# Routing constants loaded during self-attention, the first expert tile's rows selected on TensorE, and a reordered gather and scatter

**Trace summary.** The page is one execution under the profiler, slowest core; times in us unless marked ns, Lnnn a source line. Parts: engine busy times, 40 slices in busy tenths (PEclk is TensorE's granted clock), DMA queues, the critical chain, the costliest instruction groups (busy, mean ns, idle before and its releaser), DMA issues. The chain is left out here.

```text
span 1257.5 us, 17162 instructions
## 1 busy us (share of the span) xinstructions
PE 1138.7 (91%) x5961; PEld 712.0 (57%) x5961; DVE 976.9 (78%) x689; ACT 823.3 (65%) x932; POOL 183.9 (15%) x169
## 2 busy tenths in 40 slices
PE   5699999999999999999999999875978329999997
PEld 3355555555555555555555555324853318887776
DVE  4488988989888898889889888985223356888887
ACT  3177777777777777777777777725342216777776
POOL 2010100101101101111101100015100011343233
PEclk9899999999999999999999999997988559999999
DMA  7844344343343442443433434164620747899982
GB/s 224 192 118 121 83 111 104 92 123 93 99 125 80 112 123 70 124 110 82 125 97 95 115 78 101 34 212 77 150 52 1 289 173 244 351 358 343 346 334 86
DMA packets 73064, 183.83 MB, mean 146 GB/s; under 512 B 13851, under 2 KB 14875, under 8 KB 64238
## 3 DMA queue, kind: packets, MB, share of 16 engines
q1 hardware_dynamic: 69232, 172.77, 46.2%
q0 software_dynamic: 3792, 10.55, 3.2%
HBM read 101.32 MB, written 5.41 MB: 85 GB/s over the span
## 5 line engine op out<-in xcount | busy, mean ns | idle before, releaser
L520 DVE TENSOR_TENSOR den_acc<-den_acc,probs 128x2048 f32<-128x2048 f32 x192 | 456.0, 2375 | 96.5 <-ACT probs L399 89.8
L399 ACT ACTIVATE probs<-psum 128x1024 f32<-128x1024 f32 x384 | 382.2, 1027 | 191.2 <-PE psum L301 179.5
L301 PE MATMUL psum<-wide,k_stack 128*128 128x512 f32 x1024 | 338.8, 414 | 17.1 <-DMA wide<-qh 10.6
L301 PEld LDWEIGHTS psum<-wide,k_stack 128*128 128x128 f32 x1024 | 173.2, 190 | 177.0 <-issue 105.6
L338 PE MATMUL psum<-probs,v 128*32 128x512 f32 x1536 | 191.1, 600 | 0.0
L170 POOL TENSOR_TENSOR ctx_l<-ctx_raw,ctx_h 128x512 fp32r<-128x512 f32 x48 | 80.4, 1678 | 631.1 <-ACT ctx_h L403 631.1
L1606 DVE TENSOR_TENSOR wsplit_l<-w,wsplit_h 128x2048 fp32r<-128x2048 f32 x68 | 154.6, 2286 | 8.4 <-ACT wsplit_h L1602 7.8
L520 DVE TENSOR_TENSOR den_acc<-den_acc,x 128x2048 f32<-128x2048 f32 x64 | 153.0, 2390 | 0.1
L1602 ACT CAST wsplit_h<-w 128x2048 fp32r<-128x2048 f32 x68 | 129.8, 1912 | 16.7 <-PE psum L1923 16.7
L399 ACT ACTIVATE x<-psum 128x1024 f32<-128x1024 f32 x128 | 126.2, 1025 | 0.2 <-PE psum L301 0.2
L284 PE MATMUL psum<-wv_h,ctx_h 128*128 128x512 f32 x192 | 77.0, 401 | 12.7 <-DVE wv_l L480 12.5
(11 more groups left out here) (229 smaller groups left out, 1407.1 us busy)
## 6 DMA issues: line engine op xcount, KB each, us to landing
w<-in_w SPq DMA_DIRECT2D x68, 1024.0 KB, 6.5
k_stack<-k_split SPq DMA_DIRECT2D x512, 128.0 KB, 2.7
ctx_raw<-in_ctxT SPq DMA_DIRECT2D x16, 768.0 KB, 4.8
wide<-qh SPq DMA_DIRECT2D x8, 256.0 KB, 6.2
q_stack_s<-qh_s SPq DMA_DIRECT2D x8, 256.0 KB, 4.0
x_in<-in_x SPq DMA_DIRECT2D x1, 1024.0 KB, 10.7
wq<-in_Wq SPq DMA_DIRECT2D x1, 1024.0 KB, 11.5
wide<-ql SPq DMA_DIRECT2D x4, 256.0 KB, 5.6
```

The source lines that it names most:

```text
L301: last = pe.matmul(sbank(j), ks[:, g, j, c * P:c * P + P], qs[:, j, g, :], start=True, stop=True)
L399: act.activation(pr[i % RING][:, 2 * pair:2 * pair + 2, :], ps[:, pair * 1024:pair * 1024 + 1024], ACT.Exp).then_inc((ea_done, eb_done)[pa ...
L520: dve.tensor_tensor(dacc[:, g, :, :], dacc[:, g, :, :], pr[i % RING][:, :, :], ALU.add).then_inc(den_added, 1)
```

**Timings so far.**

| | us |
|---|---|
| median of 3 runs | 1258.57 |
| profiled execution, its own time | 1259.11 |
| span of its trace | 1257.5 |
| PE busy over the span | 1138.7 (91%) |
| DVE busy over the span | 976.9 (78%) |
| ACT busy over the span | 823.3 (65%) |
| POOL busy over the span | 183.9 (15%) |
| first instruction of the routing block | 979.81 from the start |
| first instruction of the expert block | 1022.95 from the start |

**Task.**

```python
logits = jnp.einsum('bsd,de->bse', x, gate_w) + gate_b
topk_s, topk_i = jax.lax.top_k(softmax(logits), 2)
onehot = jax.nn.one_hot(topk_i, n_exp)
wf = einsum('bske,bsk->bse', onehot, topk_s).reshape(-1, n_exp)
out = zeros_like(xf)
for i in range(n_exp):                     # 8 experts, 512 -> 2048 -> 512
    wi = wf[:, i:i+1]
    h = relu(xf * wi @ w1[i] + b1[i])
    y = h @ w2[i] + b2[i]
    out = where(wi > 0, y, out)            # a later expert overwrites
return x + out
```

**Modification.** Three things. The eight routing constants are loaded at the start of the self-attention block, into tiles that live on. In the routing block a 0/1 matrix with the slot's weight in place of the 1 (`chosen`) multiplies the normalised rows that are still in SBUF, so TensorE gives the first tile's rows already weighted and turned; the first gather, scale and turn are gone, and the first biases are loaded in the routing block. In the expert loop the gathers for the next tile stand at the head of a pass, and the wait for the scatter stands behind them, just ahead of the next scatter. The first split of weight chunk 2 moves from the routing block to the expert block.

```diff
 # self_attention, block.sync
                 sp.dma_start(limit[:, :], d["limit"].partition_broadcast(P)).then_inc(causal_in, 16)
+                sp.dma_start(s.gw[:, :, :], d["gate_w"].rearrange("(k p) e -> p k e", p=P)).then_inc(s.routing_in, 16)
+                sp.dma_start(s.gb[:, :], d["gate_b"].partition_broadcast(P)).then_inc(s.routing_in, 16)
+                sp.dma_start(s.tri[:, :], d["tri"]).then_inc(s.routing_in, 16)
...
                 stack_q(sp, 0)
 # feed_forward
+        def keep(dve, it):
+            turned = bank(ps, 6).rearrange("p (k n) -> p k n", n=P)
+            dve.wait_ge(xg_made, it + 1)
+            dve.tensor_copy(xg[0][:, :, :], turned).then_inc(xgh_kept, 1)
+            dve.wait_ge(xgh_kept, it + 1)
+            dve.tensor_tensor(xg[1][:, :, :], turned, xg[0][:, :, :].bitcast(F32), ALU.subtract)\
+               .then_inc(xgl_kept, 1)
 # routing block, block.sync
                     for i in range(HC):
                         sp.dma_start(raw[i][:, :, :], d["w12"][E - 1, i, :, :, :]).then_inc(w_in[i], 16)
-                    sp.dma_start(gw[:, :, :], d["gate_w"].rearrange("(k p) e -> p k e", p=P)).then_inc(loaded, 16)
...
                     sp.dma_start(x_d.rearrange("(t p) c -> p t c", p=P), x[:, :, :]).then_inc(rows_out, 16)
 # routing block, block.tensor
-                    pe.wait_ge(loaded, 128)
+                    pe.wait_ge(s.routing_in, 128)
...
+                    pe.wait_ge(chosen_done, NT)
+                    for k in range(NC):
+                        for t in range(NT):
+                            last = pe.matmul(ps[:, 6 * 512 + k * P:6 * 512 + k * P + P], xn[:, t, k * P:k * P + P],
+                                             chosen[:, t, :], start=(t == 0), stop=(t == NT - 1))
+                    last.then_inc(xg_made, 1)
 # routing block, block.gpsimd
+                    pool.wait_ge(bias_out, 64)
+                    load_biases(pool, b1_d[:, E - 1, :], b2_d[:, E - 1, :])
 # routing block, block.vector
+                    for t in range(NT):
+                        dve.tensor_scalar(chosen[:, t, :], iota[:, :], place[:, t:t + 1], what[:, t, 1, 0:1],
+                                          ALU.is_equal, ALU.mult).then_inc(chosen_done, 1)
...
-                    low(dve, 0, 2)
+                    keep(dve, 0)
                     dve.wait_ge(slots_made, 1)
 # expert block, block.gpsimd
-                    pool.indirect_dma_start(xr[:, :], **at(xn_d, 0)).then_inc(rows_in, 16)
-                    pool.wait_ge(bias_out, 64)
-                    load_biases(b1_d[:, E - 1, :], b2_d[:, E - 1, :])
                     with pool.Fori(0, tiles(pool)) as it:
                         pool.tensor_copy(read_now[:, 1:2], read_at[:, bass.ds(it, 1)]).then_inc(place_now, 1)
-                        pool.tensor_copy(write_now[:, :], write_at[:, bass.ds(it, 1)]).then_inc(place_now, 1)
-                        pool.wait_ge(scaled, it + 2)
+                        pool.wait_ge(scaled, it + 1)
...
+                        pool.indirect_dma_start(xr[:, :], **at(xn_d, 0)).then_inc(rows_in, 16)
                         pool.indirect_dma_start(res[:, :], **at(x_d, 1)).then_inc(before_in, 16)
-                        pool.indirect_dma_start(xr[:, :], **at(xn_d, 0)).then_inc(rows_in, 16)
...
+                        pool.wait_ge(out_done, it * 16 + 16)
+                        pool.tensor_copy(write_now[:, :], write_at[:, bass.ds(it, 1)]).then_inc(write_set, 1)
+                        pool.wait_ge(write_set, it + 1)
+                        pool.wait_ge(y_done, it + 2)
...
                         pool.indirect_dma_start(out, bass.IndirectOffsetOnAxis(ap=write_now[:, 0:1], axis=0), y[:, :],
                                                 None, bounds_check=T - 1, oob_is_err=False).then_inc(out_done, 16)
-                        pool.wait_ge(out_done, it * 16 + 16)
 # expert block, block.vector
-                    keep(0)
+                    low(dve, 0, 2)
                     low(dve, 0, 3)
```

More of the change, by code:

```diff
@@ L1018, in _ @@
                 sp.dma_start(limit[:, :], d["limit"].partition_broadcast(P)).then_inc(causal_in, 16)
+                sp.dma_start(s.gw[:, :, :], d["gate_w"].rearrange("(k p) e -> p k e", p=P)).then_inc(s.routing_in, 16)
+                sp.dma_start(s.gb[:, :], d["gate_b"].partition_broadcast(P)).then_inc(s.routing_in, 16)
+                sp.dma_start(s.tri[:, :], d["tri"]).then_inc(s.routing_in, 16)
+                sp.dma_start(s.iota[:, :], d["iota_m"].partition_broadcast(P)).then_inc(s.routing_in, 16)
+                sp.dma_start(s.tok[:, :], d["token"]).then_inc(s.routing_in, 16)
+                sp.dma_start(s.marks[:, :], d["marks"].partition_broadcast(P)).then_inc(s.routing_in, 16)
+                sp.dma_start(s.iota8[:, :], d["iota"][0:E].partition_broadcast(P)).then_inc(s.routing_in, 16)
+                sp.dma_start(s.iotaT[:, :], d["iota"][0:T // P + E].partition_broadcast(P)).then_inc(s.routing_in, 16)
                 stack_q(sp, 0)
@@ L1580, in feed_forward @@
         weight = sb("slot_weight", [P, TILES])
-        w1 = [sb(f"w1_{i}", [P, NC, 512]) for i in range(HC)]
+        w1 = [nc.alloc_sbuf_tensor_at(f"w1_{i}", [P, NC, 512], F32, offset=s.wide_at + 4 * i * NC * 512)
+              for i in range(HC)]
         w2 = [sb(f"w2_{i}", [P, 4, C]) for i in range(HC)]
         brow, pick = sb("bias_rows", [P, HID + C], F32R), sb("pick_rows", [P, P], F32R)
-        loaded, table_done, slots_done, rows_out = [sem(n) for n in ("r_loaded", "table_done", "slots_done", "rows_out")]
+        table_done, slots_done, rows_out = [sem(n) for n in ("table_done", "slots_done", "rows_out")]
         xn_d, x_d = [nc.dram_tensor(n, (T, C), F32).ap() for n in ("xn_d", "x2_d")]
@@ L1607, in low, with load_biases @@
                               ALU.subtract).then_inc(wl_done, 1)
+        xg = [sb(f"xg_{i}", [P, NC, P], F32R) for i in "hl"]
+        xg_made, xgh_kept, xgl_kept = [sem(n) for n in ("xg_made", "xgh_kept", "xgl_kept")]
+        def keep(dve, it):
[5 more added lines that the diff above has]
+               .then_inc(xgl_kept, 1)
+        b_in = sem("b_in")
+        def load_biases(pool, b1_src, b2_src):
+            pool.dma_start(brow[0:2, 0:HID].bitcast(F32), b1_src).then_inc(b_in, 16)
+            pool.dma_start(brow[0:2, HID:].bitcast(F32), b2_src).then_inc(b_in, 16)
         def chunk(e, i):
@@ L1620, in feed_forward @@
             pos, place, span = rb("pos", [P, NT]), rb("place", [P, NT]), rb("span", [P, NT])
-            iota, tok, marks = rb("iota", [P, P]), rb("token", [P, NT]), rb("marks", [P, TILES + 1])
+            iota, tok, marks = s.iota, s.tok, s.marks
             past = rb("past", [P, NT, TILES + 1])
-            put = rb("put", [P, NT, P])
+            put, chosen = rb("put", [P, NT, P]), rb("chosen", [P, NT, P])
             what = rb("what", [P, NT, 2, TILES])
             empty = rb("empty", [P, TILES])
-            gw, gb = rb("gate_w", [P, NC, E]), rb("gate_b", [P, E])
-            tri, iota8, iotaT = rb("tri", [P, P]), rb("iota8", [P, E]), rb("iotaT", [P, TILES])
+            gw, gb, tri, iota8, iotaT = s.gw, s.gb, s.tri, s.iota8, s.iotaT
             A = [rb(f"route{i}", [P, NT, E]) for i in range(12)]
@@ L1636, in feed_forward @@
             tabf = rb("tabf", [P, TILES + 1])
-            step, lg_made, shifted, exped, rank_made, oh_ready, put_done, slots_made, cleared = \
+            step, lg_made, shifted, exped, rank_made, oh_ready, put_done, slots_made, cleared, chosen_done = \
                 [rc.enter_context(nc.semaphore(n)) for n in ("r_step", "lg_made", "shifted", "exped", "rank_made",
-                                                             "oh_ready", "put_done", "slots_made", "r_cleared")]
+                                                             "oh_ready", "put_done", "slots_made", "r_cleared",
+                                                             "chosen_done")]
             def row(t):
@@ L1795, in _ @@
                                            ALU.subtract))
-                    for i, value in enumerate((tok, wt)):
-                        then(dve.tensor_tensor(what[:, :, i, :], past[:, :, 0:TILES],
-                                               value[:, :].unsqueeze(2).broadcast_to([P, NT, TILES]), ALU.mult))
+                    then(dve.tensor_tensor(what[:, :, 1, :], past[:, :, 0:TILES],
+                                           wt[:, :].unsqueeze(2).broadcast_to([P, NT, TILES]), ALU.mult))
+                    for t in range(NT):
+                        dve.tensor_scalar(chosen[:, t, :], iota[:, :], place[:, t:t + 1], what[:, t, 1, 0:1],
+                                          ALU.is_equal, ALU.mult).then_inc(chosen_done, 1)
+                    then(dve.tensor_tensor(what[:, :, 0, :], past[:, :, 0:TILES],
+                                           tok[:, :].unsqueeze(2).broadcast_to([P, NT, TILES]), ALU.mult))
                     for t in range(NT):
```

(56 more changed lines are left out.)

7 lines of the change are left out of this document (removed).

**After the run.** Run time went down by 1.7%.

The changed kernel takes 1237.52 us (median of 4 runs, 1236.46 to 1239.43) against 1258.47 us before on the same chip: 20.95 us less, ratio 0.9833 with a 95% interval of 0.9808 to 0.9857. The span of the profiled execution falls from 1257.5 to 1237.6 us.

What follows compares the result with a forecast made beforehand. From 980 us to the first expert product a serial chain at half clock was taken as the bound, after it a nearly full TensorE. Gains 9.5 + 5.5 + 1 + 2.5 = 18.5 us gave 1240 us, range 1234 to 1246.

Steps and rivals of the forecast that it cites:

- The constants: Routing block: gate matmuls, with constants already there, start at about 989.1 instead of 998.63; the routing chain moves 9.5 us forward.
- The first tile from SBUF: Slot matrices to first expert product: 16.7 us, mostly the gather, become about 11.2 us; gain 5.5 us.
- The clock: First expert product: if the clock has risen by then, it is 1 to 2 us shorter; 1 us taken.
- The loop: Expert loop: with the gather ahead of the scatter's wait, later tiles fall from 26.6 to about 25.8 us; 2.5 us taken.
- The end: Tail of the kernel, last y to landed scatter: stays as it was.
- The way to end slower: Expert loop: TensorE loses the weight loads' lead, tiles wait for weights; eight tiles 2.7 us longer, 1262 us; slower 0.02.

**Why the prediction was right, and where it was not.**

Forecast were 1240 us, in a range of 1234 to 1246; measured were 1237.52. The main cause of the gain is that the gate matmuls no longer wait for routing constants queued behind 4 MB of weights: moved alone, those eight loads took the kernel before from 1259.22 to 1249.55 us, 9.67 us of a gain of 20.95. The time came out close partly by luck: the loop gave 3.1 us more than forecast, and the end took back 2.1 us that were forecast as nothing. The stretches below are compared between one profiled execution of each kernel, 1257.5 and 1237.6 us long.

**The constants: 9.5 us forecast, 9.55 measured** from the start of the routing block to the slot lists (35.81 to 26.26 us; with the constants alone moved, 26.71). That it was the place in the queue was shown by another kernel: with the constants in the routing block but ahead of the weights, the gate matmuls started 6.9 us after VectorE's first memset, against 15.8 before. The last two constants had also stood behind a 1 MB store of x, whose share was not separated. By the Trainium skill (DMA: Bandwidth & Descriptors, Queues, rings and completion order) descriptors of one queue are consumed in ring order on each DMA engine; the traces agree, with 15.8 us behind the weights and 6.9 ahead of them.

**The first tile from SBUF: 5.5 us forecast, 6.20 measured** (16.69 to 10.49 us). The terms of the sum already make 11.3 us without the change of block that was to be in its 11.2. It came out shorter because the slot matmuls (0.97 us) were put ahead of VectorE's two copies (1.41 us), while the two ran beside each other, and because the new matmuls took 6.71 us where 7.0 were taken from the gate's rows. This part was read from traces; no kernel with it alone was run.

**The clock: 1 us forecast, 1.42 measured** from the first product to the first y (28.94 to 27.52 us). The condition, that the clock has risen by then, held only in part: the granted clock was 0.50 (1.2 GHz) up to 1017 us, 1.00 (2.4 GHz) from 1018 to 1020.6, and 0.50 again from 1021 to 1024, after 1.55 us in which TensorE stood idle. So the first product's twelve matmuls took 4.34 us in place of 4.92. In three other profiled executions with the same code for the first tile (the changed kernel with the constants ahead of the weights, with the scatter's wait back, and with the split held behind the add) the clock stayed at 1.00 across the same gap. There the stretch lasted 25.85 to 25.93 us, the one ahead of it 9.01 to 9.11 and not 10.49, and in the first of the three the twelve matmuls took 2.76 us. So the stretch is 3.0 us shorter than before where the clock has risen and stays, and the profiled execution of the changed kernel, the slowest of its four (1239.43 us), shows less than half of that.

**The loop: 2.5 us forecast, 5.62 measured, and this is the step that failed.** It said that TensorE waits because the gather of the next tile's rows stands behind the wait for the scatter, that a tile costs 25.8 us without such waits, and that 2.5 us of them could be had. In these terms, the seven tiles had cost 3.5 us more than 25.8 each, and all of it went, 1.0 us more than was taken; and a tile then cost 25.50 us, which is 2.1 us over seven tiles that the sum did not hold.

The cause of the waits was told by half. Before, the rows were asked for behind the wait for the scatter and, besides that, as the second of two gathers, behind that of the rows for the residual. With these two lines exchanged in the kernel before, and the scatter's wait left where it was, TensorE's waits went from 3.5 us to none, the seven intervals from 184.12 to 179.86 us, and the kernel from 1256.74 to 1251.79 us. With the wait for the scatter put back in the changed kernel, where the rows are asked for first, the seven intervals grew by only 0.9 us in the profiled execution. So the order of the gathers is enough to end the waits. Whether the place ahead of the scatter's wait is enough too was not run; an estimate from the changed kernel says yes, as even its second gather lands 15.3 to 18.5 us behind y, and ScalarE takes the rows up at 21.1.

The lower price of a tile is TensorE's pace. The 96 matmuls of a tile that use split weights take 22.26 us together in the changed kernel, and 22.50 in the kernel before with only the gathers exchanged, where no tile waits either; the tiles are 25.50 and 25.72 us. In the kernel with the constants loaded early and the tiles of the expert block at their new addresses, but the gathers and the first tile as before, neighbouring matmuls start 0.2292 us apart, against 0.2325 with the constants alone. That gave nothing there, since the seven intervals summed to 184.46 us with 5.8 us of waits for rows; it counts only where the rows are early.

How much the scatter's wait is worth over all executions stays open. The kernel with it put back had a median of 1240.87 us, 3.4 above the changed kernel, but its four runs spread over 10 us, they were not taken beside the changed kernel, and the one with a profile was the fastest. In it the rows were asked for up to 15.7 us after y and landed 21.6 us after it in the one pass in which TensorE waited, so little room is left when a landing is slow.

**The end: no change forecast, 2.13 us longer measured** (9.07 to 11.20 us). The change puts a small add on GpSimd between y and the scatter. In that moment VectorE starts a split of 2.28 us, and the add lasts 2.17 us instead of 0.19, to the split's end; the scatter's issue then begins 0.3 us into the second split and takes 2.92 us. When VectorE waited for the add, the end came after 9.49 us. That kernel took 1234.64 us in one run. Of its lead of 4.7 us over the profiled execution of the changed kernel only the 1.71 us at the end are the change's; 3.1 us lie between the slot lists and the first y, where the clock was higher.

**The way to end slower did not come.** TensorE lost the head start of the weight loads, and the DMA engines are now busy 95% to 98% of the loop (88% to 94% before), but no matmul waited for weights.

**What to carry to other kernels.**

A small load that the first instruction of a stage needs goes ahead of the large ones of its queue, or into an earlier stage where the queue is idle; the wait named "DMA" in the profile was 9 us of queue for 167 KB of constants (the sizes of the eight transfers summed). Of two gathers issued together, the one that TensorE waits for goes first; look at the landing time of each, not only at the wait ahead of both. A faster engine gained nothing in a loop whose length another chain set, so read, for each interval, which of the two came last. Keep GpSimd instructions that read SBUF out of the path to a transfer where VectorE splits at that moment. And do not take a single execution's lead for a gain before its clock has been compared.

**What the runs showed of the hardware.**

- VectorE and GpSimd stand in each other's way. A GpSimd add of 128 x 1 took 0.19 us, and 2.17 us when it met a VectorE split with both inputs in SBUF (2.28 us). The issue of an indirect DMA took 0.95 to 1.06 us where no split had begun ahead of it, and in two cases where one had begun 0.03 us ahead. Where it began 0.25 us or more into a split it took 1.8 to 2.9 us and ended 0.8 to 0.95 us after the split's end. A plain load of the biases that GpSimd issued 0.31 us into a split took its usual 0.57 us. The Trainium skill (SBUF — State Buffer, Who interferes with whom) says that a VectorE instruction with two SBUF inputs contends with a GpSimd instruction that reads SBUF; the add's 2.17 us agrees.
- Moving tiles of the expert block in SBUF (the turned rows by 8,320 bytes, the gathered rows and y by 4,096, the hidden rows and their turned parts by 64) changed the distance of neighbouring matmuls from 0.2325 to 0.2292 us; all six kinds of matmul with split weights became faster, by 1.7 to 4.2 ns. Which of the tiles did it, and by what mechanism, was not separated.
- The same 32 gate matmuls took 6.96 us in the changed kernel and 4.23 us in the kernel with the scatter's wait back. The granted clock from 988 to 993 us was 0.50 in the first and 0.84 in the second, though both had done the same work up to there. Such luck moves the spans of single executions by some us, so the stretches above were compared event by event.
